# Shared output of a mixture-of-experts layer: staged by ScalarE and stored as an accumulator's first content, in place of a VectorE addition

### What is the reference?

```python
# x: (16, 128, 256); k = layernorm(x), v = ctx; per sequence and channel a decayed scan over t:
x = x + wkv(time_decay, time_first, layernorm(x), ctx)      # exp sums aa, bb; y = num / den
xt = layernorm(x).reshape(2048, 256)
scores  = softmax(xt @ Wg.T)                                # 16 experts in 4 groups
combine = top 4 experts of the best 2 groups, weighted by their scores
h = silu(xt @ W1[e].T) * (xt @ W3[e].T)                     # inner width 176, for each chosen expert
y = sum over e of combine[:, e] * (h @ W2[e].T)
z = (silu(xt @ Ws1.T) * (xt @ Ws3.T)) @ Ws2.T               # the shared expert, inner width 352
return x + (y + z)
```

### What does the change do?

ScalarE copies the shared output of a tile, scaled by 0.5, from PSUM into a slot of `y_rows` (`stage_z`), and VectorE's `add_z` is gone. SyncE stores four tiles at a time into the even accumulator, so that this one is no longer cleared, apart from its spare rows. Three of the four stores are issued ahead of the block loads, the last one behind the first eight block loads. ScalarE waits for all four stores before its first block copy, GpSimd before its first scatter, and TensorE's first transposes wait for the staging where they waited for the addition.

```diff
--- before.py
+++ after.py
@@ -224,7 +224,8 @@
             for what in ("xT_ready", "xhi_ready", "h13_ready", "silu_ready", "h_ready", "hT_ready",
                          "hhi_ready", "y_ready"):
                 FF[kind, what] = sem(f"{kind}_{what}")
-        logits_ready, z_added, gated = sem("logits_ready"), sem("z_added"), sem("gated")
+        z_stored = [sem(f"z_stored{i}") for i in range(2)]
+        logits_ready, z_staged, gated = sem("logits_ready"), sem("z_staged"), sem("gated")
 
         vstep = sem("vstep")
         pstep = sem("pstep")
@@ -405,8 +406,15 @@
             load_weights(4)
             sp.wait_ge(zero_made, 1)
             sp.dma_start(region[ZR:ZR + P, :], zero[:]).then_inc(acc_cleared, 16)
-            for a in acc_t:
-                sp.dma_start(a, zero[:, 0:C].unsqueeze(1).broadcast_to([P, NB + 1, C])).then_inc(acc_cleared, 16)
+            sp.dma_start(acc_t[0][:, NB], zero[:, 0:C]).then_inc(acc_cleared, 16)
+            sp.dma_start(acc_t[1], zero[:, 0:C].unsqueeze(1).broadcast_to([P, NB + 1, C])).then_inc(acc_cleared, 16)
+
+            def store_z(g):
+                sp.wait_ge(z_staged, GB * (g + 1))
+                sp.dma_start(acc_t[0][:, g * GB:(g + 1) * GB], y_rows[:, g % 2 * GB:(g % 2 + 1) * GB]).then_inc(z_stored[g % 2], 16)
+
+            for g in range(G - 1):
+                store_z(g)
             sp.wait_ge(table_ready, 1)
             for g in range(G - 1):
                 sp.wait_ge(rows_scattered[g], 16 * GB * TOP)
@@ -423,6 +431,8 @@
                 need(sp, FF["r", "h_ready"], i - GR + 1)
                 need(sp, ids_ready, i - GR + 1)
                 sp.dma_start(g_rows[:, i % GR], region[ds(got[0], P), :]).then_inc(gathered[i % GR], 16)
+                if i == GR - 1:
+                    store_z(G - 1)
             sp.wait_ge(FF["r", "y_ready"], BLK)
             for i in range(YR):
                 sp.wait_ge(scattered[i], 16 * ((BLK + YR - 1 - i) // YR))
@@ -517,6 +527,8 @@
                                                 rows_x[:, g % 2, b], None).then_inc(rows_scattered[g], 16)
 
             pool.wait_ge(acc_cleared, 48)
+            for i in range(2):
+                pool.wait_ge(z_stored[i], 32)
             pool.wait_ge(fill_ready, 1)
 
             for i in range(BLK):
@@ -567,6 +579,11 @@
 
                 act.activation(dst, src, (ACT.Exp, ACT.Identity)[l], bias=shift[l][:, b:b + 1], scale=rstd[l][:, b:b + 1]
                                ).then_inc(done, 1)
+
+            def stage_z(t):
+                act.wait_ge(FF["s", "y_ready"], 2 * t + 2)
+                need(act, z_stored[t // GB % 2], 16 * (t // GB // 2))
+                act.activation(y_rows[:, t % (2 * GB)], pk[1][:, 0:C], ACT.Copy, scale=0.5).then_inc(z_staged, 1)
 
             for what, *a in order:
                 s = a[0] if a else None
@@ -608,6 +625,8 @@
                                    ).then_inc(FF["s", "xhi_ready"], 1)
                 elif what == "ffn":
                     n = s
+                    if n >= 6 and n % 2 == 0:
+                        stage_z((n - 6) // 2)
                     if n < UNITS:
                         act.wait_ge(FF["s", "h13_ready"], n + 1)
                         need(act, FF["s", "hT_ready"], n - 3)
@@ -623,10 +642,12 @@
                     need(act, comb_ready, s)
                     act.activation(score[:], masked[:], ACT.Exp).then_inc(scores_exp, 1)
 
+            stage_z(NB - 1)
             act.wait_ge(comb_ready, G)
             act.activation(tmax[:, 0:1], tsum[:, 0:1], ACT.Silu)
 
-            act.wait_ge(FF["s", "y_ready"], UNITS)
+            for i in range(2):
+                act.wait_ge(z_stored[i], 32)
 
             def x_part(i, u):
                 act.wait_ge(FF["r", "xT_ready"], i + 1)
@@ -718,7 +739,7 @@
                     if w >= 0:
                         pe.wait_ge(FF["s", "hhi_ready"], w + 1)
                         if w % 2 == 0:
-                            need(pe, z_added, w // 2)
+                            need(pe, z_staged, w // 2)
                         for c in range(2):
                             m = pe.matmul(pk[1][:, 0:C], h_s[0:IH, w % 2, c], w2_raw[0:IH, w % 2, c],
                                           start=(w % 2 == 0 and c == 0), stop=(w % 2 == 1 and c == 1))
@@ -788,7 +809,7 @@
             def turn(i, u, has, m):
                 n = 0 if m is None else u - LEAD
                 if m is None and i == -1:
-                    pe.wait_ge(z_added, NB)
+                    pe.wait_ge(z_staged, NB)
                 if has(-2):
                     pe.wait_ge(gathered[(u + 2) % GR], 16 * ((i + 2) // GR + 1 if m is None else m + (u + 2) // GR + 1))
                     need(pe, FF["r", "xhi_ready"], i + 1)
@@ -907,12 +928,7 @@
                 if 0 <= u < UNITS:
                     dve.wait_ge(gated, u + 1)
                     dve.tensor_tensor(h[:, u % 4], h[:, u % 4], bank[:, I:2 * I], ALU.mult).then_inc(FF["s", "h_ready"], 1)
-                if n >= 6 and n % 2 == 0:
-                    add_z((n - 6) // 2)
-
-            def add_z(t):
-                dve.wait_ge(FF["s", "y_ready"], 2 * t + 2)
-                dve.scalar_tensor_tensor(base[:, t], pk[1][:, 0:C], 0.5, base[:, t], ALU.mult, ALU.add).then_inc(z_added, 1)
+
 
             def recurrence(what, s):
                 g = s // 2
@@ -1121,7 +1137,6 @@
                 elif what not in ("kt", "key", "now", "xhat", "turn", "logits", "back", "ranks", "rows"):
                     recurrence(what, a[0])
 
-            add_z(NB - 1)
 
 
             taken = []
@@ -1149,7 +1164,6 @@
 
             run_blocks(dve, turn, head)
 
-            dve.wait_ge(z_added, NB)
             for n in range(NB // 2):
                 rows_ = slice(2 * n, 2 * n + 2)
                 dve.wait_ge(acc_loaded[n][0], 16)
```

### Where does the old version spend its time?

One profiled execution on the slowest core, in us unless ns is written; L12 is line 12 of the kernel. 1 busy time (PEld: TensorE's weight loads), 2 busy tenths in 40 slices (PEclk: granted clock), 3 DMA queues, 4 the chain that ended last, 5 costly groups with the idle time before them and its releaser, 6 DMA issues.

```text
span 414.1 us, 6409 instructions
## 1 busy us (share of the span) xinstructions
PE 307.9 (74%) x1460; PEld 229.2 (55%) x1461; DVE 198.5 (48%) x593; ACT 160.5 (39%) x461; POOL 223.0 (54%) x217
## 2 busy tenths in 40 slices
PE   0211286789498687989999999999999999997000
PEld 0101174566276465657777777777777777775000
DVE  6379999999999648422222222212222222221054
ACT  1443344443322222245445445545544544543000
POOL 2302221177277277771878888786666666667500
PEclk9999997999799699999999999999999999999555
DMA  7888795023023023633677777776666666545498
GB/s 240 271 272 263 202 353 193 1 95 108 15 81 110 27 95 110 190 135 102 118 142 132 133 135 135 144 140 105 107 106 111 120 101 110 91 52 63 51 313 296
DMA packets 42003, 57.65 MB, mean 139 GB/s; under 512 B 4935, under 2 KB 37831, under 8 KB 41295
## 3 DMA queue, kind: packets, MB, share of 16 engines
q1 hardware_dynamic: 26767, 35.88, 29.4%
q0 software_dynamic: 15216, 21.55, 28.1%
HBM read 29.18 MB, written 28.23 MB: 139 GB/s over the span
## 4 chain that ended last, share of the span: by engine, by line
PE 56%; DVE 29%; issue 3%; DMA 3%; ACT 3%; POOL 2%; SPq 2%; DVEq 0%; POOLq 0%; ACTq 0%
PE bank L669 42%; DVE den L948 6%; PE bank L674 5%; PE bank L663 4%; PE bank L723 3%; DVE stats L889 2%; DVE bb L929 2%; DMA acc_in<-acc_rows 2%; DVE h L906 1%; POOL acc_rows L527 1%; DVE den L939 1%; DVE aa L932 1%; DVE num L952 1%; DVE num L944 1%; SPq L431 1%
## 5 line engine op out<-in xcount | busy, mean ns | idle before, releaser
L527 POOL DMA_INDIRECT acc_rows<-y_rows,row_ids x79 | 123.2, 1559 | 60.3 <-ACT y_rows L653 30.7
L669 PE MATMUL bank<-w_raw,x_r 128*128 x316 | 106.7, 460 | 0.0
L516 POOL DMA_INDIRECT expert_rows<-rows_x,posi x64 | 64.1, 1002 | 43.0 <-DVE posi L1056 24.7
L1146 DVE COPY row_ids<-g_rows 128x1 int32 (+1 forms) x79 | 12.2, 154 | 151.7 <-ACT h L641 151.7
L669 PE MATMUL bank<-w_raw,h_r 88*128 x316 | 81.5, 380 | 0.1
L669 PEld LDWEIGHTS bank<-w_raw,h_r 88*128 88x128 f32 x316 | 59.7, 190 | 20.7 <-issue 0.5
L669 PEld LDWEIGHTS bank<-w_raw,x_r 128*128 128x128 f32 x316 | 53.8, 190 | 16.9 <-issue 0.3
L669 PE MATMUL bank<-w_raw,s_x 128*128 128x352 f32 x128 | 48.8, 507 | 2.2 <-DVE h L909 2.2
L641 ACT ACTIVATE h<-bank 128x176 f32<-128x176 f32 x79 | 25.1, 318 | 61.4 <-PE bank L669 61.4
L647 ACT ACTIVATE h_r<-bank 88x256 f32<-88x256 f32 x79 | 30.0, 380 | 37.3 <-PE bank L674 37.3
L674 PE MATMUL bank<-ident,h 128*88 128x128 f32 x222 | 42.9, 274 | 0.0
(11 more groups left out here) (153 smaller groups left out, 313.0 us busy)
## 6 DMA issues: line engine op xcount, KB each, us to landing
g_rows<-expert_rows SPq DMA_DIRECT2D x79, 136.5 KB, 2.6
acc_rows<-zero SPq DMA_DIRECT2D x2, 2176.0 KB, 18.2
acc_in<-acc_rows SPq DMA_DIRECT2D x16, 256.0 KB, 6.7
w_raw<-in_w_dram SPq DMA_DIRECT2D x3, 1056.0 KB
w_raw<-in_w_dram SPq DMA_DIRECT2D x1, 2112.0 KB
x_in<-in_x_dram SPq DMA_DIRECT2D x4, 512.0 KB, 4.9
v_in<-in_ctx_dram SPq DMA_DIRECT2D x4, 512.0 KB, 5.2
out_dram<-base SPq DMA_DIRECT2D x8, 256.0 KB, 5.4
```

The lines of the kernel that those rows point to most:

```text
L516: pool.indirect_dma_start(region, bass.IndirectOffsetOnAxis(ap=posi[:, g, at:at + 1].bitcast(U32), axis=0), rows_x[:, g % 2, b], None).the ...
L527: pool.indirect_dma_start(acc_dram[i % 2], bass.IndirectOffsetOnAxis(ap=row_ids[:, i:i + 1].bitcast(U32), axis=0), y_rows[:, i % YR, :], N ...
L669: m = pe.matmul(out_, left(c), right(c), start=(c == 0), stop=(c == 1))
```

### How long did it take before?

| | |
|---|---|
| time, median of 3 runs | 415.93 us (414.43 to 417.12) |
| the profiled execution: its time, its span | 416.1 us, 414.1 us |
| TensorE (PE) busy | 307.9 us, 74% |
| VectorE (DVE) busy | 198.5 us, 48% |
| ScalarE (ACT) busy | 160.5 us, 39% |
| GpSimd (POOL) busy | 223.0 us, 54% |
| shares of the chain that ended last | PE 56%, DVE 29%, issue 3%, DMA 3%, ACT 3% |

### What did the forecast say?

VectorE was taken to bound the kernel up to about 160 us, then TensorE to set the order until the block loop. 415.9 - 3.7 + 5.6 = 417.8 us; predicted 417.5 us, 8 times in 10 between 414.0 and 421.0.

### What happened to the run time?

Slower: a run takes 1.2% more time than it did.

The changed kernel took 421.35 us (median of 4 runs, 418.59 to 422.52), the kernel before in the same rounds 415.59 us (median of 4). The ratio is 1.0117, with a 95% interval of 1.0065 to 1.0169: slower, by about 4.9 us of 415.9. The ratios here are worked out from the runs and are not quotients of two medians (that would be 1.0139, or 5.8 us). The forecast was 417.5 us with a range of 414.0 to 421.0; the median lies 0.35 us above that range, and 420.8 us, which the ratio makes of 415.93, just inside it.

The account below looks back on a forecast made before the run.

Parts of the forecast that it names:

- The sixteen additions are worth 3.7 us on the path: Chain of waits, 60 to 184 us: removing sixteen VectorE additions of about 0.42 us each takes some 3.7 us off the path.
- The last two additions are only replaced by ScalarE copies: At 179.58 and 182.15 us: additions holding up TensorE 0.4 us each give way to ScalarE copies of about 0.37 us.
- The wait for the last store adds 5.6 us: Before the block loop: ScalarE waits for a 4.9 us store, so its first block copy starts 5.6 us later, near 188.
- ScalarE takes the copies without becoming the limit: In the VectorE-bound part: ScalarE, busy 17 of 40 and 12 of 45 us, has room for the copies.
- The side, slower: Whole kernel: 417.5 us predicted against 415.9 before; slower by over 1% had a chance of 0.20, faster by over 1% 0.08.
- The likeliest case, within 1%: Whole kernel: the changed time stays within 1% of the kernel before, chance 0.72.

### Why was the prediction right in the direction and wrong on the size?

The main cause of the slowdown: the move from VectorE to ScalarE saved nothing measurable, and the change put two costs on top, ScalarE's wait for the last store ahead of the block loop and a stretch of half clock on TensorE. The changed kernel took 1.17% more than the kernel before; with the wait moved behind the first blocks, and TensorE kept busy through its longer wait for the routing, it took 0.22% less (interval 0.9949 to 1.0006), much like the kernel before with the same busy wait (0.29% less, interval 0.993 to 1.0011). Beside the other edit, moving the wait was worth 3.1 us and keeping TensorE busy 2.4 us.

- "The sixteen additions are worth 3.7 us on the path": close, in part by luck. With the additions left out and nothing in their place, the kernel before took 1.00% less, 4.2 us, but in that kernel too TensorE fell to half clock. With TensorE kept busy as well it took 1.75% less, against 0.29% with the additions in place: some 6.1 us. So 4.2 us is a larger gain less what the half clock took back. In the profiled executions the first part of the block table (the list from which the loop takes its blocks, written by VectorE) was there at 158.5 to 159.8 us in the six without the additions, and at 160.0 and 160.4 us in the two with them; at full clock its second part followed 8.9 us later instead of 9.9 us; and the rest up to the first block copy took 11.2 us instead of 12.5 us. That is some 3.5 us in all; where the rest of the 6.1 us lies stays open.
- "The last two additions are only replaced by ScalarE copies": this step failed. Near the end of the shared part TensorE waited 0.83 us for the staging where it had waited 0.39 us for the addition; the staging copy stood behind another copy in ScalarE's order. From the second part of the block table to the end of the last shared product it took 13.0 us with staging, 12.2 us with additions and 10.9 us with neither. The last copy also pushed ScalarE's function table load behind the last product, where it had run under it: with the store's wait moved, the first block copy still came 1.8 us behind the last product, against 0.3 us before. That load took 1.28 us in the trace. The Trainium skill's "ScalarE: Activation LUTs", section "What ACT_TABLE_LOAD costs", gives about 1283 ns for such a load; the trace agrees. With TensorE kept busy in the wait for the routing, the staging costs 1.53% and the additions cost 1.46%, each uncertain by about 0.7%.
- "The wait for the last store adds 5.6 us": right mechanism, and the term was too large. Its own parts (the product at 182.5 us, 0.4 us of staging, 4.9 us of store) make 187.8 us or 5.4 us; the 5.6 came of rounding to 188. The store was waited for 3.0 us, not the 4.9 us of the input loads of its size, and from the second part of the block table to the first block copy it took 16.46 us instead of 12.54 us: 3.9 us for the term. Moving the wait brought the copy only 1.6 us forward, since the table load stands in the same place and the wait hid it. In the kernel's time it gave back 2.7 us alone and 3.1 us with TensorE kept busy; in the profiled execution of the first, another 1.3 us came from the clock, which stayed up at the loop's start.
- "ScalarE takes the copies without becoming the limit": right in the VectorE-bound part (17.84 busy us of 40), wrong at its end, as told above.
- Not in the sum at all: the clock. With the additions off VectorE, TensorE ran out of products sooner and waited longer at 156 to 159 us (2.81 us idle instead of 2.11 us ahead of the products that rank the last group's rows), and then worked at a granted clock of 0.50 from 160 to 165 us, which is 1.2 GHz of its 2.4. The stretch between the two parts of the block table grew from 9.9 to 13.3 us. With twelve unused products in that wait the clock was 1.00 there, and the stretch took 8.9 us. The Trainium skill's "TensorE: Matmul & The Clock Gate" (Part 1, "What's actually happening") describes a gate that lowers the clock of an array that was idle; the trace agrees, in this stretch and again behind the wait for the store, where the first block's products took 2.71 us instead of 1.45 us.
- The sum forecast +1.9 us, from -3.7 and +5.6; it came to about +4.9 us. The side, slower, was right. The likeliest case, within 1%, was not, and the median lay just over the range: the saving was counted in full, while the hand-over and the clock gave it back. That the total came so near the range is luck in part: the store's term was 1.7 us too large, and the half clock behind the wait for the routing, at nothing in the sum, cost 2.4 us.

### What carries over to other kernels?

Taking work from a busy engine is worth less than its price if what it feeds then waits: look at which engine idles where the freed time appears, and whether it comes out of that wait at a lower clock. When the evacuation of a result moves to another engine, follow what stands ahead of it and behind it in that engine's order, a copy, a table load or a wait, as the last hand-over before the next stage counts in full. If the only reason for an engine to wait for a store's landing is that it will overwrite the buffer, the wait belongs in front of the first write into that buffer, not in front of the stage; here that was worth 3.1 us.

### What was not expected of the hardware?

- TensorE's granted clock fell around a wait of 2.81 us and did not fall around one of 2.11 us at the same place. With ScalarE's wait for the store moved, a kernel whose code is the same up to that point, the wait was 3.09 us in the profiled execution and yet the clock was 0.67 instead of 0.50 from 160 to 165 us, with 10.4 us instead of 13.3 between the two parts of the block table. So the length of a half-clock stretch changes between executions.
- At the start of the block loop the clock fell in one profiled execution and not in another, though TensorE waited 1.44 us there in both: the first block's products took 2.71 us with TensorE kept busy earlier and the store's wait moved, and 1.45 us with the wait moved alone. What decides between the two is not shown.
- Adding twelve unused products to a kernel without the additions made it 3.1 us faster by the ratios (0.9900 to 0.9825, with intervals that overlap a little).
- The last store of 512 KB was waited for only 3.0 us; the four of this kind landed in 2.9 to 4.9 us.
